# Last stage of a four-layer kernel: gate and up biases folded into the expert weights, splits of the weights in later steps

## The diff under test

The splits of the experts move to later steps (two at step 4, two at step 5, four at step 6, where there were three at step 0, one at step 1, two each at steps 5 and 6). The last of the 128 rows of the gate and up weights is taken off the other 127 by GpSimd (`less_last`, ahead of ScalarE's rounding), its place is loaded with the bias, and the last number of each row that is sent is set to one. The two bias matmuls of gate and up go; that of down stays. The table of biases shrinks from 812 to 128 columns per expert; the last rows of the weights are loaded as a tile of their own, broadcast over the partitions.

```diff
-    eng.dma_start(w["gu_lo"][:, :, :].bitcast(F32), src_gu[0:n, :, :].rearrange("e p f -> p e f")).then_inc(w["loaded"], 16)
+    if biases is None:
+        eng.dma_start(w["gu_lo"][:, :, :].bitcast(F32), src_gu[0:n, :, :].rearrange("e p f -> p e f")).then_inc(w["loaded"], 16)
+    else:
+        zeros, bias_gu = biases
+        eng.dma_start(w["gu_lo"][0:P - 1, :, :].bitcast(F32),
+                      src_gu[0:n, 0:P - 1, :].rearrange("e p f -> p e f")).then_inc(w["loaded"], 16)
+        eng.dma_start(w["gu_lo"][P - 1:P, :, :].bitcast(F32), bias_gu).then_inc(w["loaded"], 16)
+        eng.dma_start(w["last_row"][0:P - 1, :, :],
+                      src_gu[0:n, P - 1:P, :].rearrange("e p f -> p e f").to_broadcast([P - 1, n, src_gu.shape[2]])).then_inc(
+            w["loaded"], 16)
+        eng.dma_start(w["last_row"][P - 1:P, :, :], zeros).then_inc(w["loaded"], 16)
...
-BIAS = NE * (2 * F_EXP[3] + P)
+BIAS = NE * P
...
-    splits = {0: [0, 1, 2], 1: [3], 5: [4, 5], 6: [6, 7]}
+    splits = {4: [0, 1], 5: [2, 3], 6: [4, 5, 6, 7]}
+    less_last = {0: [0, 1, 2], 1: [3, 4, 5], 2: [6, 7]}
...
-        events += [("split", e) for e in splits.get(k, [])]
+        events += [("split", e) for e in splits.get(k, [])] + [("less_last", e) for e in less_last.get(k, [])]
...
+                if kind == "less_last":
+                    pool.wait_ge(w["loaded"], w["parts"])
+                    raw_gu, _, _ = raw_parts(w, layer, r)
+                    nc.gpsimd.tensor_tensor(raw_gu, raw_gu, w["last_row"][:, r, :], ALU.subtract).then_inc(less_last, 1)
...
+                    nc.vector.memset(yrow[1][:, :, P - 1:P], 1.0)
...
                 dve.wait_ge(router_ps, r + 1)
+                if by_distance:
+                    nc.vector.memset(yrow[0][:, tiles(r), P - 1:P], 1.0)
...
+                act.wait_ge(less_last, e + 1)
                 nc.scalar.activation(gu_hi, raw_gu, ACT.Copy)
...
-                    nc.scalar.activation(yrow[1][:, tiles(r), 0:P], yrow[0][:, tiles(r), 0:P], ACT.Copy).then_inc(copied, 1)
+                    n = P - 1 if by_distance else P
+                    nc.scalar.activation(yrow[1][:, tiles(r), 0:n], yrow[0][:, tiles(r), 0:n], ACT.Copy).then_inc(copied, 1)
...
                     mm(o, y_hi[i % 3][:, :], gu_lo[:, s], start=False, stop=False)
-                    if by_distance:
-                        mm(o, bias_one[:, :], biases[:, e, s], start=False, stop=False)
                     last = mm(o, y_lo[i % 3][:, :], gu_hi[:, s], start=False, stop=True)
...
-                    last = mm(o[:, 0:P], bias_one[:, :], biases[:, e, 2 * width:2 * width + P], start=False, stop=True)
+                    last = mm(o[:, 0:P], bias_one[:, :], biases[:, e, :], start=False, stop=True)
```

More of the change, by code:

```diff
@@ L894, in _, with load_experts @@
                         busy(n, 0 if s == SEQS + 2 else 2)
-def load_experts(eng, layer, src_gu, src_down, w):
+def load_experts(eng, layer, src_gu, src_down, w, biases=None):
     n = ROUTED[layer]
@@ L925, in expert_weights @@
               "raw_down": sb("raw_down", [P, FC, P], F32)}
+    else:
+        w["last_row"] = sb("last_row", [P, n, width], F32)
     w["loaded"] = ctx.enter_context(nc.semaphore(f"e{layer}_loaded"))
-    w["parts"] = 16 + 16 * FC
+    w["parts"] = (16 if n < NE else 64) + 16 * FC
     return w
@@ L1105, in experts @@
         if by_distance:
-            dist_ready, c2_ready, c2_ps, bias_loaded, bias_high, bias_low, bias_placed, stored = (st.sem(n) for n in (
-                "dist_ready", "c2_ready", "c2_ps", "bias_loaded", "bias_high", "bias_low", "bias_placed", "stored"))
+            dist_ready, c2_ready, c2_ps, bias_loaded, bias_high, bias_low, bias_placed, stored, less_last = (
+                st.sem(n) for n in ("dist_ready", "c2_ready", "c2_ps", "bias_loaded", "bias_high", "bias_low", "bias_placed",
+                                    "stored", "less_last"))
             (c_in_var, c_in_rstd, c_y_ready, c_yT_ps, c_yT_ready, c_qk_ps, c_qk_ready, c_v_ps, c_v_ready, c_z_ps,
@@ L2856, in load_last @@
         def load_last(sp):
-            load_experts(sp, 3, a["gu3"], a["down3"], w3)
+            load_experts(sp, 3, a["gu3"], a["down3"], w3, (a["gu_zero"], a["bias_gu"]))
             sp.dma_start(g.bias[:, :].bitcast(F32), a["bias_zero"]).then_inc(g.bias_zeroed, 16)
@@ L2939, in packed @@
     a["moe3"] = np.hstack([t("L3_ffn_centroid"), iota])
-    a["bias3"] = np.hstack([f32("L3_ffn_bg"), f32("L3_ffn_b1"), f32("L3_ffn_b2")]).reshape(BIAS_ROWS, -1)
+    a["bias3"] = f32("L3_ffn_b2").reshape(BIAS_ROWS, -1)
+    a["bias_gu"] = np.hstack([f32("L3_ffn_bg"), f32("L3_ffn_b1")])[None]
+    a["gu_zero"] = np.zeros(a["bias_gu"].shape, np.float32)
     a["bias_zero"] = np.zeros((P, BIAS), np.float32)
```

## The computation

```python
def _layernorm(x, axis=-1, eps=1e-05):
    m = jnp.mean(x, axis=axis, keepdims=True)
    v = jnp.var(x, axis=axis, keepdims=True)
    return (x - m) / jnp.sqrt(v + eps)

dist = jnp.sqrt(jnp.maximum(d2, 1e-12))
w, sel = jax.lax.top_k(dist, K)                       # K = 2
w = jax.nn.softmax(w.astype(jnp.float32), axis=1).astype(x.dtype)
for e in range(E):                                    # E = 8, D = 128, H = 342
    h = jax.nn.silu(xs @ Wg[e] + bg[e]) * (xs @ W1[e] + b1[e])
    out = out + we[:, e:e + 1] * (h @ W2[e] + b2[e])
```

## Baseline

| what | us |
|---|---|
| median of 3 runs | 1195.56 (1192.88 to 1196.74) |
| the profiled execution | 1189.49 |
| its span | 1187.8 |

### One profiled run, no edit

How to read it: one execution, slowest core, us unless ns; L and a number is a source line. 1 busy time by engine, 2 the same in 40 slices (tenths; PEclk the granted TensorE clock), 3 DMA queues, 4 the chain that set the end, 5 groups by cost and what they waited for, 6 DMA issues and landing times. The chain is left out here.

```text
span 1187.8 us, 24294 instructions
## 1 busy us (share of the span) xinstructions
PE 954.6 (80%) x8101; PEld 748.9 (63%) x8101; DVE 718.2 (60%) x1952; ACT 572.1 (48%) x1193; POOL 460.5 (39%) x528
## 2 busy tenths in 40 slices
PE   6899875879974888897789999999988655239990
PEld 5566655769964556555676677776667544239990
DVE  5677635746646777773666677665445557635554
ACT  2677642435543467673545544444423343325552
POOL 2466564524434212212432333333433515733332
PEclk9999985989997899998999999999998777559995
DMA  8212110112221111110400111011116300111113
GB/s 282 65 50 65 50 35 14 45 38 53 58 67 32 56 56 57 56 57 21 139 19 2 38 38 37 14 27 37 38 37 201 129 1 14 35 43 49 53 44 106
DMA packets 80904, 67.05 MB, mean 56 GB/s; under 512 B 6753, under 2 KB 73592, under 8 KB 80402
## 3 DMA queue, kind: packets, MB, share of 16 engines
q1 hardware_dynamic: 76274, 57.04, 16.8%
q0 software_dynamic: 4512, 8.47, 2.2%
HBM read 39.30 MB, written 26.58 MB: 55 GB/s over the span
## 5 line engine op out<-in xcount | busy, mean ns | idle before, releaser
L454 DVE TENSOR_REDUCE a_rowmax<-a_banks 128x4 f32<-128x1024 f32 (+1 forms) x112 | 136.7, 1221 | 59.2 <-PE a_banks L721 28.8
L2314 POOL TENSOR_TENSOR a_both<-a_probs 128x512 f32<-128x512 f32 x64 | 86.7, 1355 | 159.3 <-ACT a_probs L2539 159.3
L576 ACT ACTIVATE a_probs<-a_banks 128x1024 f32<-128x1024 f32 x112 | 114.9, 1026 | 59.8 <-PE a_banks L707 47.9
L1207 POOL DMA_INDIRECT acc<-m_result,m_yb x77 | 75.5, 980 | 141.0 <-DVE m_result L1498 74.0
L2539 ACT ACTIVATE a_probs<-a_banks 128x1024 f32<-128x1024 f32 x64 | 65.5, 1024 | 88.6 <-PE a_banks L2598 88.6
L1607 ACT ACTIVATE m_gate<-m_banks 128x352 f32<-128x352 f32 (+1 forms) x93 | 42.8, 460 | 94.5 <-PE m_banks L1797 94.4
L2445 DVE TENSOR_REDUCE a_rowmax<-a_banks 128x4 f32<-128x1024 f32 x64 | 78.0, 1219 | 14.6 <-PE a_banks L2575 14.6
L1200 POOL DMA_INDIRECT rows<-m_yrow,m_idx x64 | 63.3, 989 | 43.5 <-issue 21.9
L2612 PE MATMUL a_banks<-a_probs,a_V 128*64 128x256 f32 x512 | 69.4, 392 | 0.6 <-ACT a_craw L2528 0.6
L1478 DVE TENSOR_TENSOR m_h<-m_banks,m_gate 128x342 f32<-128x342 f32 (+1 forms) x55 | 28.4, 517 | 61.3 <-ACT m_gate L1607 61.2
L749 PE MATMUL a_banks<-a_probs,a_V 128*32 128x256 f32 x720 | 59.7, 404 | 6.6 <-ACT a_raw L564 6.1
(11 more groups left out here) (378 smaller groups left out, 2799.1 us busy)
## 6 DMA issues: line engine op xcount, KB each, us to landing
rows<-fill SPq DMA_DIRECT2D x16, 520.0 KB, 4.3
a_factor<-recip_rows SPq DMA_DIRECT2D x28, 256.0 KB, 4.7
rows<-fill SPq DMA_DIRECT2D x15, 455.0 KB, 3.9
m_yb<-rows SPq DMA_DIRECT2D x77, 65.0 KB, 1.8
f_expert<-in_experts SPq DMA_DIRECT2D x16, 257.5 KB, 3.1
m_parts<-acc SPq DMA_DIRECT2D x16, 256.0 KB, 4.8
bias<-in_bias_zero SPq DMA_DIRECT2D x1, 3248.0 KB, 21.2
e_gu_lo<-in_gu SPq DMA_DIRECT2D x1, 2736.0 KB
```

The costliest lines, as they stand in the source:

```text
L454: nc.vector.reduce_max(o, src, AX).then_inc(rowmax_ready, 1)
L576: nc.scalar.activation(probs[h][:, k, :, :], ps[:, 4:6, :], ACT.Exp, scale=SCALE).then_inc(exp_done, 1)
L1207: nc.gpsimd.indirect_dma_start(acc.rearrange("k n d -> (k n) d"), bass.IndirectOffsetOnAxis(yb[b % YB][:, P:P + 1].bitcast(U32), 0), resul ...
L2314: nc.gpsimd.tensor_tensor(both[u % 4][:, :, :], p[:, :, 0, :], p[:, :, 1, :], ALU.add).then_inc(both_ready, 1)
```

## Forecast, written ahead of the run

It took TensorE to bound the block loop and a chain through all engines to bound the attention with routing ahead of it. Sum: -12.5 - 4.9 - 2.5 + 1 = -19 us, giving 1176.5 us, range 1169 to 1186.

## On the chip

New time over old: 1.168, so slower.

The changed kernel took 1395.77 us (median of 4 runs, 1387.88 to 1399.2), the kernel before 1196.15 us beside it: a ratio of 1.168, 95% interval 1.162 to 1.173. The profiled execution has a span of 1392.5 us, 204.7 us more than that of before.

The account below looks back on a forecast made before the run.

Parts of the forecast that it names:

- loads grow in one place and shrink by as much in another: Loads of weights and biases: growth and shrinkage were taken to balance, with no term in the sum.
- Two bias matmuls fewer per block: Loop over 39 routed blocks, paced by TensorE: two matmuls of 0.16 us leave each block, 39 x 0.32 = 12.5 us.
- The splits out of the attention's first steps: Channel attention ahead of the loop: 4.9 us from three splits before the first scores, some 2.5 us from the fourth expert's.
- the 4.9 us forecast for the first scores: Start of attention: scores ready at 952.6, taken by VectorE at 957.5 behind three expert splits; without these, 4.9 us earlier.
- GpSimd's subtractions: Attention: estimated 1.9 us each, fitting between GpSimd's powers while it idles, at a loss of about 1 us.
- The splits in later steps: Later steps, where GpSimd's row sends are the chain: cost little, 6 us of room for two more splits (2.6 us).
- The slow ending: Last stage: subtractions twice as long hold up powers, block loop falls back to 2.5 us; about 1205 us, slower 0.04.

## Looking back

### Why the prediction was wrong

The forecast was 19 us faster, 1176.5 us; measured were 200 us slower.

The main cause is the two new loads. Their 127 partitions put each of them on a single DMA engine: 26 GB/s, a mean share of 0.06 to 0.07 of 16 engines, 101 and 110 us in which the queue takes nothing else and the barrier ahead of the last stage waits. With the two loads cut into 112 and 15 partitions the DMA engines moved 264 GB/s and the kernel took 1201.2 us, 195 less; cut into 122 and 5, with two engines and 51 GB/s, 1279.5; and the kernel before, given one load of 127 partitions and nothing else, went from 1197.3 to 1292.9.

The step of the prediction that failed is its sentence that loads grow in one place and shrink by as much in another. It counted bytes. It asked neither how many engines would carry them nor where in the queue they stand, and both went wrong:

- Engines. 128 rows became 127. The Trainium skill states the rule in "DMA: Bandwidth & Descriptors", section "Why a DMA increments its semaphore by 16 and not by 1": a copy runs on the largest number of engines up to 16 that divides the slowest dimension of both sides, and it names 127 partitions as a case of one engine. The traces agree: 0.06 to 0.07 at 127 partitions, 0.13 at 122. The trace of before held a hint without the page: its load of 86 partitions ran at 41 GB/s, where the loads around it reach 200 to 440.
- Place. The bias table's 2.7 MB stood last, and nothing waited for them to land. The last rows' 2.7 MB stand ahead of that slow load of 86 partitions, behind which SyncE must still issue. With the cut loads the stage before took 56.3 us instead of 48.1, though the bytes were the same. Without the subtractions it took 58.7; with the last rows left out as well, 45.7, and the kernel 1182.4. No run moved the last rows' loads to the queue's end, so that it is their place which costs is argued and not shown.

The remaining terms, one by one:

- Two bias matmuls fewer per block, forecast 12.5 us. Right in kind, too large: a block went from 2.51 to 2.36 us, 5.7 us over 38 blocks. TensorE no longer runs without a pause: the step from the last matmul of a block to the first of the next grew from 0.125 to 0.266 us on the mean. In the kernel with cut loads it was 0.257 us; with the next expert's number read into TensorE's register earlier it went to 0.11 us and a block from 2.34 to 2.28 us, as new pauses came up at the transposes. The prediction had checked the operands of the later products, not the read of the expert's number.
- The splits out of the attention's first steps, forecast 7.4 us. Right in kind, too small: without the subtractions the attention reached its first send in 48.5 us, 9.9 earlier than before. Of the 4.9 us forecast for the first scores, 4.5 came (14.0 us into the stage instead of 18.5).
- GpSimd's subtractions, forecast 1 us. Too small. Their own length was about right (1.6 to 1.8 us against an estimate of 1.9), and GpSimd's powers did not wait for them; but VectorE stood still beside them. Leaving them out of the kernel with cut loads brought the first send 6.6 us forward (5 to 7 over all traces with and without them) and the kernel from 1201.2 to 1195.6 us, with intervals of the ratio to before that overlap.
- The splits in later steps, forecast to cost little. The sends took 2.0 to 2.4 us longer, with or without subtractions (4.1 in the trace with the early read); that the splits do this is likely, but no run moved them alone.

In sum the last stage itself gained 9.4 us instead of 19, and the stage before, with the loads, took 202 more.

The slow ending that the prediction named, with GpSimd's subtractions holding up the powers and the loop falling back to 2.5 us, did not come about. No rival of it looked at the stage before, though the edit to the loads was in the diff.

### What to carry to other kernels

When an edit changes a transfer's shape, count the partitions, not only the bytes: 127 instead of 128 cost a factor of ten here (26 GB/s against 264), and a pair of 112 and 15 gave it back. A load that is issued early is still on the path if a later issue of the same queue, or a barrier, stands behind it; look at the issue times of the queue, not at the landing alone. And when the busiest engine loses work, read what else happens once per block on it: here the pause at the head of a block grew from 0.125 to 0.266 us when two matmuls went.

### What the runs showed of the hardware

- A load on one engine holds up the engine that issues the next ones: an issue of 21 KB lasted 101 us behind it. Rates by partitions, with runs of 2736 bytes: 25 to 26 GB/s at 127 (one packet on its way at a time), 51 at 122 (two at a time); with runs of 512 bytes, 41 GB/s at 86.
- VectorE stands still beside some GpSimd instructions: four centrings of 128x128 took 5.09 us beside three subtractions of together 4.81 us, and 1.12 us where the subtractions were left out; an addition of two SBUF tensors took 2.13 us, elsewhere 0.69. The Trainium skill, "SBUF — State Buffer", section "Who interferes with whom", has the two engines share one pair of ports as an exclusive lock, in which the engine that issues second is blocked altogether. The numbers agree: three of the four centrings took 1.64 to 1.67 us each, one beside each subtraction of 1.63 to 1.64, and the fourth, after the last subtraction, 0.34. They ended at 1166.99 us, the subtractions at 1166.64.
- TensorE's read of the expert's number into a register, ahead of the matmuls that use it, lengthens the step there by some 0.14 us per block (0.257 less 0.11). Read in the middle of the matmuls, it left that step at 0.11; the block became 0.06 us shorter.
